# Feed-forward tiles of two sizes, and scatters that add straight into the output

### What is the reference?

```python
# x (32, 112, 256), ctx (32, 375, 256); 16 heads of 64; 8 experts, top 2, hidden size 1024
x = x + tanh(g_xattn) * attention(ctx, layernorm(x), ...)   # keys: ctx and latents, 487 a batch
# feed-forward, over T = 3584 tokens
xf = layernorm(x).reshape(T, 256)
scores = softmax(xf @ gate_w)
topk_scores, topk_idx = top_k(scores, 2);  topk_scores /= sum(topk_scores)
h = gelu(xf @ w1[e] + b1[e])
y = h @ w2[e] + b2[e]
x = x + tanh(g_ffn) * sum over the two chosen experts of score * y
```

### Which lines change?

The 35 tiles of 256 rows become 38: 28 pairs (256 rows) and 10 singles (128 rows); the last 30 follow one another as pair, pair, single. Every operation of a single works on half the rows. A tile below 6 waits for the units of experts up to two further than its number, and the units between the tiles are done by step 3 instead of step 5. The table of which expert a tile belongs to is worked out by a longer series of small VectorE operations. The sums are the output's own rows; a scatter leaves out the rows past the last token, and the copy at the end is gone.

```diff
+PAIR_TILES, SINGLE_TILES = 28, 10
+TILES = PAIR_TILES + SINGLE_TILES
+HALVES = 2 * PAIR_TILES + SINGLE_TILES
+AHEAD = 2
+ORDER = [("pair", n) for n in range(PAIR_TILES - 2 * SINGLE_TILES)]
+for n in range(SINGLE_TILES):
+    first = PAIR_TILES - 2 * SINGLE_TILES + 2 * n
+    ORDER += [("pair", first), ("pair", first + 1), ("single", n)]
+def halves_of(t):
+    kind, n = ORDER[t]
+    return (2 * n, 2 * n + 1) if kind == "pair" else (2 * PAIR_TILES + n,)
+def rows_of(t):
+    return HALF * len(halves_of(t))
+def moved_of(t):
+    return 16 * sum(len(halves_of(u)) for u in range(t % 2, t + 1, 2))
...
-TILE_SPLITS = {-2: (14,), -1: (15, 16), 0: (17, 18, 19), 1: (20, 21, 22), 2: (23, 24, 25), 3: (26, 27, 28), 4: (29, 30), 5: (31,)}
+TILE_SPLITS = {-2: (14, 15), -1: (16, 17), 0: (18, 19, 20), 1: (21, 22, 23), 2: (24, 25, 26, 27), 3: (28, 29, 30, 31)}
...
-    sums = dram("sums_dram", [TOKENS + ROWS, D])
+    sums = out.rearrange("b p d -> (b p) d")
...
             for s in range(2):
-                sp.wait_ge(summed[s], (TILES + 1 - s) // 2 * 32)
-            per = TOKENS // 4
-            for n in range(4):
-                sp.dma_start(out.rearrange("b p d -> (b p) d")[n * per:(n + 1) * per].rearrange("(q r) d -> q (r d)", q=128),
-                             sums[n * per:(n + 1) * per].rearrange("(q r) d -> q (r d)", q=128)).then_inc(out_stored, 16)
-            sp.wait_ge(out_stored, 64)
+                sp.wait_ge(summed[s], moved_of(TILES - 1 - (TILES - 1 - s) % 2))
...
-                    pool.wait_ge(summed[(t - 1) % 2], ((t - 1) // 2 + 1) * 32)
-                for a in range(2):
-                    n = 2 * t + a
-                    pool.indirect_dma_start(sums, bass.IndirectOffsetOnAxis(ap=sums_row[:, n:n + 1], axis=0), yw_sb[:, t % 2, a], None, compute_op=ALU.add).then_inc(summed[t % 2], 16)
+                    pool.wait_ge(summed[(t - 1) % 2], moved_of(t - 1))
+                for a, n in enumerate(halves_of(t)):
+                    pool.indirect_dma_start(sums, bass.IndirectOffsetOnAxis(ap=sums_row[:, n:n + 1], axis=0), yw_sb[:, t % 2, a], None,
+                                            bounds_check=TOKENS - 1, oob_is_err=False, compute_op=ALU.add).then_inc(summed[t % 2], 16)
...
-                    if n < E:
-                        pe.wait_ge(unit_low, 4 * (n + 1))
+                    rows = rows_of(n)
+                    if n + AHEAD < E:
+                        pe.wait_ge(unit_low, 4 * (n + AHEAD + 1))
...
-                                    last = nc.tensor.matmul(h_ps[m][:, c * ROWS:c * ROWS + ROWS], experts[:, bass.ds(e1, 1), at:at + 128].rearrange("p o f -> p (o f)"),
-                                                            (xt_hi, xt_lo)[x_][:, n % 2, k], start=(k == i == 0), stop=(k == KD - 1 and i == 2))
+                                    last = nc.tensor.matmul(h_ps[m][:, c * rows:c * rows + rows], experts[:, bass.ds(e1, 1), at:at + 128].rearrange("p o f -> p (o f)"),
+                                                            (xt_hi, xt_lo)[x_][:, n % 2, k, 0:rows], start=(k == i == 0), stop=(k == KD - 1 and i == 2))
...
-                    for r in range(2):
+                    rows = rows_of(t)
+                    for r in range(rows // HALF):
```

More of the change, by code:

```diff
@@ L27, with expert_index @@
 ROWS = 256
-TILES = (TOKENS * TOPK + E * (ROWS - 1)) // ROWS
-HALVES = 2 * TILES
-EXPERT_HALVES = TOKENS // 128
-TABLE_ROWS = 252
+HALF = 128
+PAIR_TILES, SINGLE_TILES = 28, 10
+TILES = PAIR_TILES + SINGLE_TILES
+HALVES = 2 * PAIR_TILES + SINGLE_TILES
+SEGMENTS = 2 * E
+EXPERT_HALVES = TOKENS // HALF
+TABLE_ROWS = 252
+AHEAD = 2
[10 more added lines that the diff above has]
+    return 16 * sum(len(halves_of(u)) for u in range(t % 2, t + 1, 2))
+def expert_index(t):
+    kind, n = ORDER[t]
+    return n if kind == "pair" else PAIR_TILES + n
 X_SCALE = 1024.0
@@ L259, in program @@
         table_fill = xn_sb
[L260 to L266, removed]
+        least_end = sb("least_end", [128, E])
+        list_row = sb("list_row", [128, E])
+        expert_step = sb("expert_step", [128, SEGMENTS])
+        reached = sb("reached", [128, 2, SEGMENTS])
+        spare_words = picked[:, :, :, :].rearrange("p n k e -> p (n k e)")
+        count_i = spare_words[:, 0:E].bitcast(I32)
+        blocks_i = spare_words[:, E:2 * E].bitcast(I32)
+        pairs_i = spare_words[:, 2 * E:3 * E].bitcast(I32)
+        pairs_f = spare_words[:, 3 * E:4 * E]
+        left = spare_words[:, 4 * E:5 * E]
+        pair_end = spare_words[:, 40:41 + E]
+        own_pairs = spare_words[:, 49:49 + E]
+        single = spare_words[:, 57:58 + E]
+        single_row = spare_words[:, 66:66 + E]
+        ends = spare_words[:, 74:74 + SEGMENTS]
+        offset = spare_words[:, 90:91 + SEGMENTS]
+        offset_step = spare_words[:, 107:107 + SEGMENTS]
         found = sb("found", [128, 2])
@@ L311, in program @@
         g_high = sem("g_high"); g_ready = sem("g_ready"); y_done = sem("y_done"); y_ready = sem("y_ready"); y_weighed = sem("y_weighed")
-        summed = [sem("summed0"), sem("summed1")]; out_stored = sem("out_stored")
+        summed = [sem("summed0"), sem("summed1")]
         block = st.enter_context(nc.Block())
@@ L328, in kq_count @@
             return 10 * b + (5 if h == 0 else 10)
-        POOL_BASE, POOL_COUNT = 19, 4
+        POOL_BASE, POOL_COUNT = 23, 4
         LAST_PAIR = PAIRS - NP
@@ L392, in expert @@
         def expert(engine, t):
-            return engine.value_load(tile_expert[0:1, t:t + 1], min_val=0, max_val=E - 1)
+            n = expert_index(t)
+            return engine.value_load(tile_expert[0:1, n:n + 1], min_val=0, max_val=E - 1)
         @block.sync
@@ L432, in _ @@
             sp.dma_start(table.rearrange("(r a) n -> r (a n)", a=2), table_fill[0:TABLE_ROWS // 2].rearrange("p a d -> p (a d)")).then_inc(filled, 16)
-            sp.dma_start(sums[TOKENS:TOKENS + ROWS].rearrange("(p a) d -> p a d", a=2), spare_fill[:, :, :]).then_inc(filled, 16)
             for t in STEPS:
@@ L470, in _ @@
                     if ob == 0:
-                        sp.wait_ge(filled, 32)
+                        sp.wait_ge(filled, 16)
                     sp.wait_ge(x2_done, ob + 1)
@@ L516, in _ @@
             pool.memset(table_fill[:, :, :], 0.0).then_inc(pool_step, 1)
-            pool.memset(spare_fill[:, :, :], 0.0).then_inc(pool_step, 1)
-            pool.wait_ge(pool_step, 14)
+            pool.wait_ge(pool_step, 13)
             pool.iota(table_fill[:, :, :].rearrange("p a (n w) -> p a n w", w=2)[:, :, :, 0], pattern=[[128, 2], [1, 128]], base=TOKENS, channel_multiplier=0,
@@ L523, in _ @@
             pool.iota(entry[:, :, :, 0], pattern=[[LQ, NB], [0, TOPK]], base=0, channel_multiplier=1, allow_small_or_imprecise_dtypes=True).then_inc(pool_step, 1)
-            pool.wait_ge(pool_step, 18)
-            pool.tensor_scalar(tile_of[:, 0:1], row_no[:, :], 0.5, None, ALU.mult).then_inc(pool_step, 1)
+            pool.wait_ge(pool_step, 17)
+            pool.iota(least_end[:, :], pattern=[[1, E]], base=1 - AHEAD, channel_multiplier=0, allow_small_or_imprecise_dtypes=True).then_inc(pool_step, 1)
+            pool.iota(list_row[:, :], pattern=[[EXPERT_HALVES, E]], base=0, channel_multiplier=0, allow_small_or_imprecise_dtypes=True).then_inc(pool_step, 1)
+            pool.memset(expert_step[:, :], 1.0).then_inc(pool_step, 1)
+            pool.wait_ge(pool_step, 20)
+            pool.memset(least_end[:, E - 1:E], float(PAIR_TILES)).then_inc(pool_step, 1)
+            pool.memset(expert_step[:, E - 1:E], float(1 - E)).then_inc(pool_step, 1)
+            pool.memset(expert_step[:, SEGMENTS - 1:], 0.0).then_inc(pool_step, 1)
             pool.wait_ge(pool_step, POOL_BASE)
@@ L605, in _ @@
                     if ob == 0:
-                        pool.wait_ge(filled, 32)
+                        pool.wait_ge(filled, 16)
                     pool.wait_ge(rank_done, n + 1)
@@ L763, in _ @@
                             act.wait_ge(o_low, PAIRS // 2)
+                        rows = rows_of(t + 1)
                         for c in range(2):
-                            last = act.activation(g_sb[:, m % 2, c * ROWS:c * ROWS + ROWS], h_ps[m][:, c * ROWS:c * ROWS + ROWS], ACT.Gelu,
+                            last = act.activation(g_sb[:, m % 2, c * rows:c * rows + rows], h_ps[m][:, c * rows:c * rows + rows], ACT.Gelu,
                                                   bias=b1_sb[:, bass.ds(e1, 1), m * 2 + c:m * 2 + c + 1].rearrange("p o c -> p (o c)"), scale=undo[:, 6:7])
@@ L771, in _ @@
                         if t >= 3:
-                            act.wait_ge(summed[(t - 1) % 2], (t - 1) // 2 * 32)
-                        for a in range(2):
-                            n = 2 * (t - 1) + a
+                            act.wait_ge(summed[(t - 1) % 2], moved_of(t - 3))
+                        for a, n in enumerate(halves_of(t - 1)):
```

(56 more changed lines are left out.)

### What did one profiled run look like?

How to read it: one execution, slowest core, us unless ns; L and a number is a source line. 1 busy time by engine, 2 the same in 40 slices (tenths; PEclk the granted TensorE clock), 3 DMA queues, 4 the chain that set the end, 5 groups by cost and what they waited for, 6 DMA issues and landing times. The chain is left out here.

```text
span 1820.3 us, 42338 instructions
## 1 busy us (share of the span) xinstructions
PE 1663.3 (91%) x15046; PEld 1165.6 (64%) x15046; DVE 1316.1 (72%) x3073; ACT 1199.0 (66%) x2733; POOL 1255.9 (69%) x1350
## 2 busy tenths in 40 slices
PE   1899999999999999999999999999952999999995
PEld 0456666666666666666666666655642889999994
DVE  4677787777878777787777777787644876666662
ACT  2587777777877777787777777777753654444442
POOL 5387777777778888887888878886674344555442
PEclk9999999999999999999999999999975999999998
DMA  4167776676667678676766766655777432233334
GB/s 148 35 139 137 149 148 137 144 154 138 145 133 148 138 145 152 137 141 132 144 135 148 143 132 136 132 101 103 167 145 225 134 59 48 48 51 52 53 48 105
DMA packets 597544, 223.37 MB, mean 123 GB/s; under 512 B 535202, under 2 KB 587984, under 8 KB 596892
## 3 DMA queue, kind: packets, MB, share of 16 engines
q1 hardware_dynamic: 581804, 202.18, 52.8%
q0 software_dynamic: 15536, 18.49, 6.6%
HBM read 71.39 MB, written 20.76 MB: 51 GB/s over the span
## 5 line engine op out<-in xcount | busy, mean ns | idle before, releaser
L532 POOL TENSOR_TENSOR p_parts<-p_space,p_parts 112x487 f16<-112x487 f32 x512 | 559.3, 1115 | 141.2 <-ACT p_parts L669 140.2
L660 ACT ACTIVATE p_space<-scores_ps,shift 112x487 f32<-112x487 f32 x508 | 335.2, 664 | 8.9 <-POOL p_parts L532 4.4
L715 ACT ACTIVATE k_hi<-proj_ps 128x488 fp32r<-128x488 f32 x256 | 148.0, 578 | 265.9 <-PE proj_ps L1129 265.8
L885 DVE TENSOR_SCALAR_CACHE_REDUCE passed<-scores_ps 112x487 f16<-112x487 f32 x502 | 302.3, 659 | 24.6 <-PE scores_ps L1153 24.5
L669 ACT ACTIVATE p_parts<-p_space 112x487 f16<-112x487 f32 x512 | 276.3, 607 | 0.0
L960 DVE SCALAR_TENSOR_TENSOR v_sb<-proj_ps,v_sb 128x512 f16<-128x512 f32 (+1 forms) x256 | 176.6, 690 | 136.7 <-ACT v_sb L729 130.0
L765 ACT ACTIVATE o_space<-scores_ps,b_sb,undo 128x256 f32<-128x256 f32 x280 | 139.4, 559 | 195.2 <-PE scores_ps L1283 191.4
L636 POOL DMA_INDIRECT sums_dram<-pt_space,ot_space x70 | 117.7, 1682 | 191.9 <-ACT pt_space L775 178.2
L954 DVE TENSOR_TENSOR k_lo<-proj_ps,k_hi 128x488 fp32r<-128x488 f32 x256 | 169.3, 661 | 93.4 <-ACT k_hi L715 92.9
L1184 PE MATMUL pv_ps<-v_sb,pt_space 128*128 128x128 f16 x2048 | 218.0, 221 | 7.9 <-DVE o_space L1006 6.0
L1129 PE MATMUL proj_ps<-kv_hi,wkv_hi 128*128 128x488 f16 x512 | 191.5, 374 | 36.7 <-POOL kv_lo L559 13.5
(11 more groups left out here) (232 smaller groups left out, 3563.1 us busy)
## 6 DMA issues: line engine op xcount, KB each, us to landing
w_part<-in_L_ffn_w_dram SPq DMA_DIRECT2D x64, 256.0 KB
arena<-in_L_ffn_w_dram SPq DMA_DIRECT2D x28, 512.0 KB
ctx_sb<-in_ctx_dram SPq DMA_DIRECT2D x32, 375.0 KB
pt_space<-p_parts SPq DMA_TRANSPOSE x256, 4.0
x_sb<-in_x_dram SPq DMA_DIRECT2D x32, 112.0 KB
res_sb<-in_x_dram SPq DMA_DIRECT2D x32, 112.0 KB
sums_dram<-x_sb SPq DMA_DIRECT2D x32, 112.0 KB, 2.8
xn_dram<-xn_sb SPq DMA_DIRECT2D x32, 112.0 KB, 2.1
```

Of the source, the lines that this page charges most:

```text
L532: pool.tensor_tensor(p_parts[0:LQ, p % PS, h, 1, 0:LK], p_f[0:LQ, p % 2, h, 0:LK], p_parts[0:LQ, p % PS, h, 0, 0:LK], ALU.subtract).then_i ...
L660: act.activation(p_f[0:LQ, p % 2, h, 0:LK], score_bank(p, h)[0:LQ, 0:LK], ACT.Exp, bias=shift[0:LQ, p // 2 % 2, n:n + 1], scale=-1.0, accu ...
L715: act.activation(k_hi[:, j], ps[:, 0:LKP], ACT.Copy).then_inc(kq_high, 1)
L885: dve.tensor_scalar(passed_of(p, h), score_bank(p, h)[0:LQ, 0:LK], P_SHIFT, None, ALU.add, ALU.min, accum_out=shift[0:LQ, p // 2 % 2, n:n ...
```

### What were the times without the change?

| | us |
|---|---|
| median of 3 runs (lowest, highest) | 1821.69 (1819.88, 1821.77) |
| the profiled execution: its time, its span | 1821.99, 1820.3 |
| TensorE busy in the span | 1663.3 (91%) |
| VectorE, ScalarE, GpSimd busy | 1316.1, 1199.0, 1255.9 |
| TensorE busy in 1400 to 1440, granted clock | 33.50 of 40, 0.83 |
| TensorE busy in 1600 to 1650, granted clock | 50.00 of 50, 1.00 |
| TensorE busy in 1790 to 1821, granted clock | 7.83 of 31, 0.71 |

### What happened to the run time?

Change in run time: +0.63%.

The changed kernel is slower: 1833.52 us (median of 5 runs, 1831.78 to 1835.24) against 1821.77 us (5 runs, 1819.88 to 1824.89) for the kernel before, a ratio of 1.0063 with a 95% interval of 1.0049 to 1.0077. The profiled execution took 1833.28 us, with a span of 1831.5.

The account below looks back on a forecast made before the run. TensorE was taken to set the feed-forward's pace, 10.92 us per 256-row tile. Singles -19.2, end -15.5, waits +20, routing +1 and clock +3 summed to -11 us, so 1811 us, range 1796 to 1822.

Parts of the forecast that it names:

- The wait for weight units: Feed-forward's start, tiles 2 to 5: TensorE waits about 22 us for VectorE's weight units, 2.5 before; some 20 us lost.
- 3 us were put on that: Feed-forward's start: gaps of this size may lower the granted clock for part of these tiles, 3 us lost.
- The forecast's way to a slower outcome: Tiles 2 to 7: gaps keep TensorE's clock lower, unit 31 comes later; another 15 us, 1826 us; chance of slower 0.09.
- The gain from singles: Feed-forward tiles: a single halves everything, 33 tiles' worth instead of 35; 21.8 us less, 2.6 hidden, 19.2 gained.
- The end: Kernel's end: the copy to the output (13.6 us) and the last tile's second scatter (1.9) fall away.
- The start: Ahead of tile 0: longer routing chain, 21 small operations for 9, mostly hidden behind the entries' landing; 1 us lost.

### Why was the prediction wrong?

The forecast was 1811 us, 11 us faster; the kernel came out 11.75 us slower. The main cause of the slowdown, 24.2 us lost around the waits for weight units, was foreseen; of the gain meant to outweigh it, 19.2 us from the smaller tiles, 3.5 us came.

**The wait for weight units: right in cause, a little small.** Every tile below 6 waits for the units of experts up to two further on, and VectorE finishes those only after a tile's w2 product: ahead of tile 2 it worked on three from 1430.86 on, while that w2 product had ended at 1430.0. The prediction put waits of 3.5, 4.7, 5.9 and about 8 us on tiles 2 to 5; the trace shows 3.5, 4.6, 5.8 and 8.5, 22.5 us together, against 2.5 before. Behind them the w1 products of these four tiles took 29.4 us instead of 21.6, at a granted clock of 0.58 in the first 3 us of tile 2's and 0.50 in those of tile 5's; 3 us were put on that and it was 7.8. From tile 0 to tile 7 the kernel lost 24.2 us in all, where 23 were forecast, but that is close in part by luck: the w1 products of tiles 0 and 1 and the gap between them, which the forecast left as they were, took 2.8 us less than before in this execution. The forecast's way to a slower outcome, a lower clock all through tiles 2 to 7, did not come: each of the four slower products was followed by a w2 product of 5.40 us, and the w1 products of tiles 6 and 7 took 5.40 us too. With the wait and the steps of the units put back, and nothing else, the kernel took 1807.0 us, 0.9915 of the kernel before; with the wait alone put back, 1809.7 us. So the wait is the main cause of the slowdown: without it and the earlier steps, the same tiles and scatters are 15 us faster than the kernel before.

**The gain from singles: the step that failed.** The prediction said that a tile of 128 rows costs half of one of 256, since matmuls of 112 columns in the query projection, each with a new weight, follow one another every 0.05 us; it counted 19.2 us gained. From tile 7 to the end of the next-to-last tile's w2 product the kernel gained 3.5 us (305.4, then 301.9). Groups of pair, pair, single took 28.5 to 29.1 us (one 30.1) and not 27.3, and the 48 narrow matmuls of a single's w1 product 3.1 to 3.2 us. The projection's matmuls have fixed addresses; those of the feed-forward take the expert's place from a register, and 32 register instructions stand among the 48 of a w1 product. In the trace they start 0.124 us apart, 4.0 us for 32 (4.1 in the single looked at). A w1 product of 256 columns takes 5.24 us and hides that; one of 128 columns, which takes 2.68 us with fixed addresses, does not. With fixed addresses on TensorE (always expert 0) and the reading kept that loads the tile's expert into a register, groups fell to 27.4 to 27.7 us (one 28.7) and the kernel to 1820.9 us from 1833.5; with the reading gone too, to 1818.8 us. The other engines hardly held it up: from tile 7's w1 product on, the trace of the changed kernel names one wait of TensorE for a gather, 0.8 us, and one for VectorE, 0.7 us.

With fixed addresses the 48 narrow matmuls took 2.68 us, 55.8 ns each. The Trainium skill, in "TensorE: Matmul & The Clock Gate" under "Wait — 56ns, not 53.3ns?", gives back-to-back matmuls of 128 columns at the full clock 55.6 ns from start to start; the trace agrees. In "Advanced Engine Details and Errata", under "Sequencer Loop", it says that a sequencer reads instructions in order, queues those for the engine and executes control instructions itself; a single's w1 product that starts at full pace and slows down once the matmuls queued ahead are used up fits that.

**The end: right in direction, 2 us too large.** The prediction took 13.6 us for the copy and 1.9 for the last tile's second scatter. From the next-to-last tile's w2 product to the span's end the kernel gained 13.5 us (27.7, then 14.3). With the scatter straight into the output as the only change, the kernel before took 1812.8 us instead of 1822.1, 9.3 us less, and in its profiled execution the end came 11.4 us sooner after the last scatter. The time from the copy's issue to the span's end held 2 us or so that the kernel pays at its end in any case.

**The start: the routing as forecast, 3 us more ahead of it.** One microsecond was put on the longer routing, the working out of which expert a tile belongs to; tile 0 began 4.0 us later. TensorE's last counting of entries ahead of the routing, in the kernel before:

```profile
1373.94 0.55 PE L1237 MATMUL proj_ps<-member,before_me 112*112 112x16 f32 x2 [2.49 <-DVE member L900]
```

and after the change:

```profile
1376.89 0.55 PE L1293 MATMUL proj_ps<-member,before_me 112*112 112x16 f32 x2 [2.49 <-DVE member L940]
```

So 3.0 us were there before the routing, and from this row to tile 0's w1 product the changed kernel took 1.0 us more (31.35, then 30.33 before). Of the 3.0, 2.3 were there at TensorE's first row (24.19, then 26.45). In four kernels with the changed kernel's attention, those with the wait alone or the wait and the steps put back and the two with fixed addresses, the row above began at 1375.18, 1373.78, 1376.85 and 1374.34. So the 3 us likely differ from one execution to the next. That is argued from one profile each, and not shown.

So of the 22 us between forecast and trace, 15.7 are the singles, 3 the stretch ahead of the routing, 2 the end and 1.2 the waits and the products behind them.

### What carries over to other kernels?

Half the rows in a tile are half the time only if the engine's own instruction stream keeps up: when a tile is made smaller, count the register instructions and readings that stand among its matmuls, and measure the pace on matmuls that have them. A wait set for the worst case of the data is paid for any data; put the work that it waits for ahead of it in the other engine's order, or it stands in full in front of every tile that it guards. A transfer at the end is worth its span less what the end of the kernel costs anyway.

### What did the runs show of the hardware that was not expected?

- Register instructions among matmuls, most of them 0.124 us apart and 32 to a product, slowed 48 matmuls of 128 columns from 2.68 us to 3.1 to 3.2 us, and w2 products near them started some 0.4 us late. With matmuls of 256 columns, 48 took 5.24 us with them and without.
- Waits of much the same length did not always cost clock. One of 2.46 us ahead of tile 7 in the kernel before was followed by a w1 product of 5.41 us, at a granted clock of 1.00 throughout; one of 2.23 us at the same tile, in the changed kernel with the wait and the units' steps put back, by one of 7.08 us, whose clock was 1.00 in its first microsecond and 0.54 in the two after it. What decides it isn't settled by these runs.
